# Six-step sums, the high channels' y as two time halves on 128 rows, and a new order of TensorE's slots in a selective-scan kernel

**Profiler page.** How to read it: one execution, slowest core, us unless ns; L and a number is a source line. 1 busy time by engine, 2 the same in 40 slices (tenths; PEclk the granted TensorE clock), 3 DMA queues, 4 the chain that set the end, 5 groups by cost and what they waited for, 6 DMA issues and landing times.

```text
span 11901.9 us, 500467 instructions
## 1 busy us (share of the span) xinstructions
PE 9752.2 (82%) x224288; PEld 5219.9 (44%) x224288; DVE 8643.2 (73%) x8404; ACT 6499.6 (55%) x9893; POOL 7880.6 (66%) x4027
## 2 busy tenths in 40 slices
PE   7888888888888888888888888888887888888887
PEld 3444344443444434444344443444434444344443
DVE  4878658886588865888567885688856888568885
ACT  4555545555455554555455555555545555455554
POOL 3777637776477754777547775577745777457774
PEclk9989889898989989999898998899988999888998
DMA  3444224442244422444234451344413444134541
GB/s 93 132 132 133 76 71 132 132 135 74 74 135 134 136 65 80 134 133 138 60 88 132 132 139 54 95 134 139 132 44 102 134 132 137 39 104 132 138 134 36
DMA packets 853330, 1301.52 MB, mean 109 GB/s; under 512 B 517231, under 2 KB 518800, under 8 KB 785148
## 3 DMA queue, kind: packets, MB, share of 16 engines
q1 hardware_dynamic: 752892, 1135.15, 34.0%
q10 hardware_dynamic: 98304, 134.35, 4.4%
HBM read 832.67 MB, written 33.55 MB: 73 GB/s over the span
## 4 chain that ended last, share of the span: by engine, by line
PE 57%; issue 15%; DVE 10%; ACT 9%; POOL 5%; SPq 1%; ACTq 1%; DMA 1%; POOLq 1%; DVEq 0%
PE ps L1026 24%; PE ps L1049 17%; DVE arena L1398 7%; PE ps L944 5%; ACT arena L681 5%; PE ps L969 3%; PE ps L974 2%; ACT L625 2%; PE ps L996 2%; POOL arena L494 2%; ACT arena L625 1%; POOL arena L511 1%; SPq L408 1%; POOL arena L519 1%; PE ps L985 1%
## 5 line engine op out<-in xcount | busy, mean ns | idle before, releaser
L1398 DVE TENSOR_TENSOR_SCAN arena<-arena,ps 128x512 f32<-128x512 f32 x6144 | 7279.3, 1251 | 928.7 <-PE ps L1026 750.2
L494 POOL TENSOR_TENSOR arena<-arena 128x1024 f32<-128x1024 f32 x3072 | 6658.3, 2180 | 1924.3 <-DVE arena L1398 1438.3
L681 ACT ACTIVATE arena<-arena,negA 128x512 f32<-128x512 f32 x6144 | 3931.7, 712 | 2690.6 <-PE ps L1049 2248.8
L1026 PE MATMUL ps<-arena 64*32 64x128 f32 x196608 | 4065.1, 297 | 1617.5 <-DVE arena L1398 934.0
L1026 PEld LDWEIGHTS ps<-arena 64*32 64x32 f32 x196608 | 3182.6, 112 | 3232.9 <-issue 3201.8
L1049 PE MATMUL ps<-arena,gather 128*32 128x512 f32 x12288 | 2352.3, 652 | 76.2 <-issue 49.1
L479 POOL TENSOR_TENSOR arena<-arena,u_hi 128x512 f32<-128x512 f32 x256 | 326.4, 1275 | 928.6 <-ACT arena L625 927.7
L944 PE MATMUL ps<-arena,wconv 96*64 96x512 f32 (+1 forms) x2304 | 828.3, 625 | 23.7 <-issue 23.7
L649 ACT ACTIVATE arena<-ps 128x256 f32<-128x256 f32 (+1 forms) x512 | 250.5, 491 | 1089.9 <-PE ps L996 1044.2
L1049 PEld LDWEIGHTS ps<-arena,gather 128*32 128x32 f32 x12288 | 392.9, 114 | 932.5 <-issue 872.9
L969 PE MATMUL ps<-u_lo,xw_lo 128*128 128x512 f32 x1024 | 603.7, 672 | 66.9 <-SPq L164 47.1
(11 more groups left out here) (155 smaller groups left out, 5932.8 us busy)
## 6 DMA issues: line engine op xcount, KB each, us to landing
arena<-b_runs SPq DMA_DIRECT2D x512, 1024.0 KB, 7.1
arena<-arena SPq DMA_DIRECT2D x4096, 64.0 KB
arena<-c_rows SPq DMA_DIRECT2D x2048, 128.0 KB, 3.5
arena<-arena ACTq DMA_DIRECT2D x2048, 64.0 KB
arena<-in_x SPq DMA_DIRECT2D x128, 192.0 KB, 2.6
out_tokens<-arena SPq DMA_DIRECT2D x64, 192.0 KB, 2.4
c_rows<-arena SPq DMA_DIRECT2D x256, 32.0 KB, 3.9
b_runs<-arena SPq DMA_DIRECT2D x512, 16.0 KB
```

Of the source, the lines that this page charges most:

```text
L494: pool.tensor_tensor(ch.weighed(s)[:, :, flip], ch.span(s)[:, :, flip], c_row[:, :, flip], ALU.mult).then_inc(weighted, 1)
L681: act.activation(ch.span(s, a), delta_rep[:, g, :], ACT.Exp, scale=negA[:, ch.k, i:i + 1]).then_inc(decay_ready, 1)
L1026: mm = pe.matmul(to, du_t[ch.par][rows, k, g * CW:(g + 1) * CW], spots[rows, j, :, :], start=True, stop=True)
L1398: dve.tensor_tensor_scan(ch.span(s, a)[:, flip], ch.span(s, a)[:, flip], drive(ch.drive_in(s))[:, :, a][:, flip], before, ALU.mult, ALU.ad ...
```

**Timings so far.**

| what | before |
|---|---|
| median of 3 runs (lowest to highest) | 11887.85 us (11880.13 to 11912.28) |
| profiled execution: own time, span | 11903.69 us, 11901.9 us |
| granted TensorE clock, mean | 0.896 |
| busy: PE, DVE, POOL, ACT | 82%, 73%, 66%, 55% |
| L1398 scan, 128x512, x6144 | 1251 ns each |
| L1026 fill, x196608 | 297 ns each (they overlap), 4065.1 us busy |
| L1049 sums, x12288 | 652 ns each (they overlap), 2352.3 us busy |
| L969, L974 projection, 128x512, x1024 each | 672 and 610 ns each (the first overlaps) |
| chain that ended last | PE 57%, issue 15%, DVE 10%, ACT 9% |

**Computes.**

```python
B_SZ, H, W, D_MODEL = (8, 64, 64, 96)
D_INNER, D_STATE, DT_RANK, K = (192, 16, 6, 4)
...
xs = jnp.stack([s0, s1, s0[..., ::-1], s1[..., ::-1]], axis=1)
x_dbl = jnp.einsum('bkdl,kcd->bkcl', xs, x_proj_weight)
dts, Bs, Cs = jnp.split(x_dbl, [DT_RANK, DT_RANK + D_STATE], axis=2)
dts = jnp.einsum('bkrl,kdr->bkdl', dts, dt_projs_weight)
delta = jax.nn.softplus(dts + dt_projs_bias[None, :, :, None])
A = -jnp.exp(A_logs).reshape(K, D_INNER, D_STATE)
...
def step(hst, inp):
    u_t, d_t, B_t, C_t = inp
    hst = hst * jnp.exp(d_t[..., None] * A) + (d_t * u_t)[..., None] * B_t[:, :, None, :]
    return (hst, jnp.einsum('bkdn,bkn->bkd', hst, C_t))
...
ys = jnp.moveaxis(yL, 0, -1) + Dk[None, :, :, None] * xs
```

**Modification.** The sums become two batches of six steps. In banks 6 and 7 a group's sum takes 32 rows; the two high groups (4 and 5) are now summed as two time halves of 256 columns each, the first on rows 0 to 63 and the second on rows 64 to 127 of bank 7. The turned B, which had rows 64 to 127, moves to columns 256 to 319 of that bank, on all 128 rows. The first batch of a chunk is summed in slots 7 and 8, the second in slot 3 of the next chunk, both calls together and ahead of `turn_b`. The second matmul pair of the projection is split over slots 1 and 2, with the fill of step 4 between its halves; the fills of steps 5, 6 and 7 stand together in slot 4, behind sums and `turn_b`. VectorE takes y in three instructions in place of two, between the scans of step 6. ScalarE's softplus, `save_bt` and `load_delta` move by a slot or two.

```diff
--- before.py
+++ after.py
@@ -194,7 +194,7 @@
         du = [cv(T) for _ in range(2)]
         bc_raw = cv(T)
         t_l = [cv(T) for _ in range(2)]
-        b_t = cv(2 * NB * NS).rearrange("p (h i n) -> p h i n", h=2, n=RUN)
+        b_t = cv(NB * NS).rearrange("p (i n) -> p i n", n=RUN)
         hst = [cv(2 * TILE).rearrange("p (a t) -> p a t", t=TILE) for _ in range(NSTEP)]
         zeros = arena[:, ARENA - FLEN // P:ARENA]
 
@@ -267,10 +267,10 @@
             return bank(SMALL)[0:rows, at:at + cols]
 
         Y_BANK, PAIRS = 6, 3
-        SUM_SLOTS = {6: (0, 0), 8: (0, 1), 9: (1, 0), 11: (1, 1), NSTEP + 3: (2, 0), NSTEP + 4: (2, 1)}
+        SUM_SLOTS = {7: (0, 0), 8: (0, 1)}
+        TURNED_B = slice(HALF, HALF + NB * NS)
 
         GROUPS = (4, 5, 0, 1, 2, 3) * NPR
-        BT_ROWS = slice(DHI, P)
 
         def drive(i):
 
@@ -381,7 +381,7 @@
                     wait_apart(sp, bt_saved, ch.n(1, 1))
                     for h in range(2):
                         spots = bass.AP(f_dram[par].tensor, f_dram[par].offset + h * FLEN, [[TROW + RUN, TB], [PITCH, NPR * NB], [1, RUN]])
-                        sp.dma_start(spots, b_t[BT_ROWS, h, :, :]).then_inc(b_written, 16)
+                        sp.dma_start(spots, b_t[h * TB:(h + 1) * TB, :, :]).then_inc(b_written, 16)
 
                     def load_b(pr):
                         if not ch.first:
@@ -638,7 +638,7 @@
                     act.wait_ge(b_turned, ch.n(1, 1))
                     if not ch.first:
                         act.wait_ge(b_written, ch.n(16 * 2, 0))
-                    act.activation(b_t[BT_ROWS], bank(Y_BANK + 1)[BT_ROWS, 0:2 * NB * NS].rearrange("p (h i n) -> p h i n", h=2, n=RUN), ACT.Copy).then_inc(bt_saved, 1)
+                    act.activation(b_t, bank(Y_BANK + 1)[:, TURNED_B].rearrange("p (i n) -> p i n", n=RUN), ACT.Copy).then_inc(bt_saved, 1)
 
                 def save_du(ch, v):
 
@@ -673,7 +673,7 @@
 
                     pr, g = s // NG, GROUPS[s]
                     if not ch.first:
-                        act.wait_ge(summed, ch.n(3, s // 4 - 2))
+                        act.wait_ge(summed, ch.n(NPR, s // NG + 1 - NPR))
                     if pr == 0:
                         act.wait_ge(delta_loaded[g // 2], ch.n(32 * NJ, 32 * NJ))
                     for a in range(2):
@@ -693,13 +693,14 @@
                             decays(ch, s + AHEAD)
                         elif nx:
                             decays(nx, s + AHEAD - NSTEP)
-                        if nx and s == 3:
+                        if nx and s == 2:
                             softplus(nx, 0)
                             softplus(nx, 1)
-                        if nx and s == 4:
+                        if nx and s == 3:
                             save_bt(nx)
+                        if nx and s == 5:
                             load_delta(nx, 4)
-                        if nx and s == 5:
+                        if nx and s == 7:
                             load_delta(nx, 5)
 
                 chunks(act, b, body, pre)
@@ -979,9 +980,9 @@
                     if not ch.first:
                         wait_apart(pe, bt_saved, ch.n(1, 0))
                     r = slice(ch.d0, ch.d0 + NS)
-                    for h in range(2):
-                        for k in range(NB):
-                            to = bank(Y_BANK + 1)[BT_ROWS, h * NB * NS:(h + 1) * NB * NS].rearrange("p (q k n) -> p q k n", k=NB, n=RUN)[:, :, k, :]
+                    for k in range(NB):
+                        for h in range(2):
+                            to = bank(Y_BANK + 1)[h * TB:(h + 1) * TB, TURNED_B].rearrange("p (q k n) -> p q k n", k=NB, n=RUN)[:, :, k, :]
                             mm = pe.matmul(to, bc_raw[r, steps(h, k)], ident[r, ch.d0:ch.d0 + NS].rearrange("p (q n) -> p q n", n=RUN), start=True, stop=True)
                     mm.then_inc(b_turned, 1)
 
@@ -1038,16 +1039,22 @@
                     fill(ch, 1)
                     fill(ch, 2)
 
-                def sum_states(ch, batch, a):
-
-                    if batch == 0 and a == 0 and not ch.first:
-                        pe.wait_ge(y_saved, ch.n(2, 0))
-                    pe.wait_ge(weighted, ch.n(NSTEP, 4 * batch + 4))
-                    for s in range(4 * batch, 4 * batch + 4):
+                def sum_states(ch, batch, a, nx=None):
+
+                    if batch == 0 and a == 0:
+                        pe.wait_ge(bt_saved, (nx or ch).n(1, 1))
+                        if not ch.first:
+                            wait_apart(pe, y_saved, ch.n(3, 0))
+                    pe.wait_ge(weighted, ch.n(NSTEP, NG * (batch + 1)))
+                    first, last = batch == 0 and a == 0, batch == NPR - 1 and a == 1
+                    for s in range(NG * batch, NG * (batch + 1)):
                         g = GROUPS[s]
-                        bk, row = (Y_BANK, CW * g) if g < 4 else (Y_BANK + 1, CW * (g - 4))
-                        mm = pe.matmul(bank(bk)[row:row + CW, :], gather[:, :], ch.weighed(s, a),
-                                       start=(s < NG and a == 0), stop=(s >= NG and a == 1))
+                        if g < 4:
+                            mm = pe.matmul(bank(Y_BANK)[g * CW:(g + 1) * CW, :], gather[:, :], ch.weighed(s, a), start=first, stop=last)
+                        else:
+                            for h in range(2):
+                                row = h * DHI + (g - 4) * CW
+                                mm = pe.matmul(bank(Y_BANK + 1)[row:row + CW, 0:HALF], gather[:, :], ch.weighed(s, a)[:, h * HALF:(h + 1) * HALF], start=first, stop=last)
                     if a == 1:
                         mm.then_inc(summed, 1)
 
@@ -1064,12 +1071,17 @@
                             fill(ch, s + 2)
                         if s == 1 and nx:
                             project_lo(nx, 1)
+                        if s == 2 and nx:
                             project_hi(nx, 1)
-                        if s == 2 and nx:
+                        if s == 3 and not ch.first:
+                            sum_states(before, NPR - 1, 0)
+                            sum_states(before, NPR - 1, 1)
+                        if s == 3 and nx:
                             turn_b(nx)
-                        if s == 3:
+                        if s == 4:
                             fill(ch, 5, nx)
-                        if 3 <= s < 7:
+                            fill(ch, 6)
+                        if 4 <= s < 7:
                             fill(ch, s + 3)
                         if s == 7 and nx:
                             turn_du(nx, 0)
@@ -1082,12 +1094,10 @@
                         if s == 11 and nx:
                             fill(nx, 2)
                         if s in SUM_SLOTS:
-                            sum_states(ch, *SUM_SLOTS[s])
-                        if not ch.first and s + NSTEP in SUM_SLOTS:
-                            sum_states(before, *SUM_SLOTS[s + NSTEP])
+                            sum_states(ch, *SUM_SLOTS[s], nx)
                     if nx is None:
-                        sum_states(ch, 2, 0)
-                        sum_states(ch, 2, 1)
+                        sum_states(ch, NPR - 1, 0)
+                        sum_states(ch, NPR - 1, 1)
 
                 chunks(pe, b, body, pre)
                 rendezvous(pe, b, 1)
@@ -1367,22 +1377,28 @@
 
             def image(b, f):
 
-                def add_sums(ch):
+                def add_sums(ch, turned=None):
 
                     cols = bass.ds(ch.t0, T)
-                    r, low = slice(ch.r0, ch.r0 + DHI), slice(0, DHI)
-                    lo, hi = (y_d[:, cols], y_a[:, cols])[ch.dir], y_hi[r, cols]
-                    dve.wait_ge(summed, ch.n(3, 3))
+                    r = slice(ch.r0, ch.r0 + DHI)
+                    lo = (y_d[:, cols], y_a[:, cols])[ch.dir]
+                    halves = [(bank(Y_BANK + 1)[h * DHI:(h + 1) * DHI, 0:HALF], bass.ds(ch.t0 + h * HALF, HALF)) for h in range(2)]
+                    dve.wait_ge(summed, ch.n(NPR, NPR))
+                    if turned:
+                        dve.wait_ge(bt_saved, turned.n(1, 1))
                     if ch.kk == 0:
                         dve.scalar_tensor_tensor(lo, u_lo[:, 0, cols], dsum[:, 0:1], bank(Y_BANK), ALU.mult, ALU.add).then_inc(y_saved, 1)
-                        dve.scalar_tensor_tensor(hi, u_hi[r, cols], dsum[r, 1:2], bank(Y_BANK + 1)[low, :], ALU.mult, ALU.add).then_inc(y_saved, 1)
+                        for part, at in halves:
+                            dve.scalar_tensor_tensor(y_hi[r, at], u_hi[r, at], dsum[r, 1:2], part, ALU.mult, ALU.add).then_inc(y_saved, 1)
                     elif ch.kk == 2:
                         dve.tensor_copy(lo, bank(Y_BANK)).then_inc(y_saved, 1)
-                        dve.tensor_copy(hi, bank(Y_BANK + 1)[low, :]).then_inc(y_saved, 1)
+                        for part, at in halves:
+                            dve.tensor_copy(y_hi[r, at], part).then_inc(y_saved, 1)
```

(9 more changed lines are left out.)

**Outcome.** Faster: a run takes 2.8% less time than it did.

The changed kernel takes 11561.19 us (median of four runs, 11549.17 to 11577.78) against 11890.38 us: ratio 0.9722, 95% interval 0.9703 to 0.9741, faster by 329 us or 1.29 us for each of the 256 chunks. The forecast was 11,690 us, 200 us less than before, with a range of 11,480 to 11,900.

A forecast was written before the change was run, and what follows sets the result against it. VectorE, busy some 30 of 37.1 us per chunk, was taken to idle nearly only for TensorE. Shorter sums, less a new wait at step 5, were counted as 0.8 us per chunk, 205 us in all: 11,690 us, range 11,480 to 11,900.

The forecast's parts named there:

- the main cause: Scan stage, sum calls: shorter sums take 2.1 us of TensorE off each chunk, some 540 us over 256 chunks.
- one step had the wrong sign: Slots 1 and 2, split projection: the fill of step 4 comes 1 us earlier, so its wait shrinks.
- The wait ahead of y goes and a new one comes: VectorE: the 3.9 us wait for sums goes; a new wait of about 2.6 to 3 us comes at step 5.
- The run of TensorE's work that makes this wait: From scan 2 to step 5's fill: 7.5 us of TensorE work against 4.9 us of scans 3 and 4.
- the strongest way to a slower kernel: Sum slot late at low clock, delaying ScalarE's step 6 decays: 0.8 us lost per chunk, 12,090 us; slower: 0.12.
- The waits for the other fills shrink by a part: Other fills: waits shrink as slots 9 and 11 lose their sums and step 4's fill comes earlier; no separate size.
- VectorE's third instruction: Taking y on VectorE: the added instruction costs 0.1 to 0.2 us.
- The fill of step 4 comes 1 us earlier: TensorE's fill of step 4: 1 us earlier, given as a reason that waits for the other fills shrink.
- the prediction's own sum: Whole scan stage, all terms together: 0.8 us gained per chunk, 205 us in all.

**Why the prediction held, and which of its steps did not.**

The forecast was a gain of 200 us with a range of 11,480 to 11,900 us; the kernel went from 11890.38 to 11561.19 us, a gain of 329 us (ratio 0.9722). The direction, the range and the main cause were right; the size was short by two fifths, and one step had the wrong sign.

**The main cause is TensorE time taken out of the sums, in places where VectorE waits for TensorE.** With the new order kept but the half sums of each call issued twice (sums busy for 1.8 us more per chunk), the kernel took 11859.14 us, ratio 0.9953: of 2.8% only 0.5% was left. The prediction took 2.1 us per chunk out of TensorE from the durations of calls on two and on four groups of rows (1.91 and 1.07 us), with 1.5 us for a new call. The trace has 1.32 us for a new call at full clock, from start to start, and the sums' busy time fell from 2352.3 to 1817.6 us, 2.1 us per chunk as forecast; TensorE as a whole was busy for 485 us less, 1.9 us per chunk. The Trainium skill, in "TensorEngine Tiling (Array Packing)", section "Tiling Modes", says that tiles of the array operate independently, so that matmuls on different ones run in parallel. By that rule four sums on four groups of 32 PSUM rows pass in about the time of one, and the traces agree: 1.07 us for four on four groups, 1.91 us for four on two, and 1.05 us for two on two (the old order with two of the four left out).

**The wait ahead of y goes and a new one comes: right.** The prediction let 3.9 us of waiting for the sums disappear and a wait of 2.6 to 3 us appear at step 5, whose fill now stands behind the sums and the turned B. Measured: 3.91 us gone, and 2.98 us at step 5, where 0.56 us had been. The run of TensorE's work that makes this wait was counted at 7.5 us from the end of scan 2 to the end of step 5's fill; in chunks without pauses and at full clock scan 5 starts 7.15 us after scan 2. One term of it was too large for a reason that the prediction did not name: the turned B took 0.64 us and not 1.10. In the change its small matmuls alternate between the two halves of bank 7's rows, where all of them wrote rows 64 to 127 before; no run put that back, so why it is shorter and what this gave the kernel are open. When the sums were put behind the fills of steps 5 and 6 instead, the kernel took 12168.87 us (ratio 1.0212): the wait passed to ScalarE's decays of step 6, which need those sums, and the scan of step 6 waited 3.16 us. So late decays, which the prediction named as the strongest way to a slower kernel, are a real mechanism, but not in the changed kernel's order: there step 6 waits 0.01 us.

**"The waits for the other fills shrink by a part": mis-sized, and one of them grew.** The prediction counted 0.8 us per chunk in all. Its named terms (3.9 us gone, 2.6 to 3 us come, 0.1 to 0.2 us for VectorE's third instruction) already give 0.7 to 1.2 us, so the count left next to nothing for the other fills. VectorE's idle time fell by 1.74 us between 300 and 1,200 us of the span (7.15 to 5.41), the period by 1.45 us, and the whole run by 1.29 us per chunk. Steps 3, 4 and 11 gave 0.24, 0.09 and 0.38 us. But step 10 went from 0.93 to 1.46 us: its fill now stands behind both the turned `du`, which must wait for scan 7, and a sum call that used to come before that. With sums added to that call and the next one, step 10 waited 2.27 us, so it does hang on the sums in front of its fill. All other fills together thus gave 0.25 us. The larger miss is at step 5: the net was 2.42 us, not the 2.6 to 3 us that were set against y, because 0.56 us of waiting had been there before. Taking y in three instructions cost 0.15 us (1.34 to 1.49 us from its start to the next scan), as forecast. With these terms the sum comes to 1.6 us (3.91 - 2.42 + 0.25 - 0.15), near the 1.45 us of the period. That the measured time lies within the range is in part luck: the range was 420 us wide, and the split of the projection, booked as a small help, cost 180 us. Without it the kernel took 11402.80 us, below the range.

**"The fill of step 4 comes 1 us earlier": true of the fill, wrong as a gain.** The prediction booked the split of the second projection as a help. With the projection whole in slot 1 again the kernel took 11402.80 us, ratio 0.9572 against 0.9722: the split costs about 180 us. VectorE's wait at step 4 is about the same either way (0.47 and 0.53 us), but its wait at step 5 is 2.98 us with the split and 1.97 us without. What ends last there is TensorE's run of work up to the fill of step 5. The split leaves TensorE waiting for scan 2 with half a projection still to do, and does that half behind the fill: from the fill of step 3 to that of step 5 takes 9.27 us, and 8.13 us with the projection whole. About 0.4 us of this are longer pauses that the trace calls issue (idle time in which TensorE waited for nothing that the trace shows). In chunks without any pause and at full clock the two differ by only 0.25 us there (7.86 and 7.61 us) and the waits at step 5 by 0.41 us (2.36 and 1.95 us). So the order itself is shown for less than half of the loss; the rest goes with more pauses and a lower clock in this stretch, whose cause is open.

**Where the time stands counts, and the prediction's own sum was not enough to see it.** In the old order, with the sums of steps 0 and 1 left out (the sums busy for 500 us less, nearly what the change saves), the kernel took 11747.07 us, 168 us less: VectorE's wait ahead of y stayed (3.91 and 3.86 us), since the shortened calls stood elsewhere. In the new order added half sums cost 1.43 us per chunk when all of them (1.73 us) stood in front of the fill of step 5 (11961.94 us), and 0.99 us when all of them (1.96 us) stood in the calls behind the turned `du` (11844.68 us). The gain of 329 us is thus more than that of short sums in the old order (168 us) and of the new order with long sums (56 us) together; the two comparisons do not put the work in the same slots, so the rest isn't shared out further.

**What to carry to other kernels.**

- When small matmuls are summed on column groups of the array, deal them so that every call has all groups in use, and cut the odd ones in halves along time to fill the last round; then ask in which slot the saved time stands.
- Find, for each wait of the engine that sets the pace, the whole run of the other engine's work that ends it. A piece moved from before one buffer's fill to behind it gains nothing if the run up to a later fill ends the longer wait, as here, where it cost 180 us; and work that is ready should stand where its engine would wait anyway.
- A wait that disappears at one step is to be followed to the next: here 3.91 us ahead of y became 2.42 us more at step 5 and 0.53 us more at step 10.

**What the runs showed that was not expected.**

- TensorE pauses inside a fill with nothing that the trace shows it to wait for. These pauses total 503.1 us on the fills of the kernel before and 733.4 us on those of the kernel after (735.8 us with the projection whole), though the kernel after is faster; a pause was 2.06 us long in the fill of step 4 that starts at 460.26 us. The number of TensorE's instructions does not order them: the kernel with every half sum issued twice has 236,576 matmul records and 663.6 us of them, the kernel after 228,384 and 733.4 us, and the old order with sums left out 222,240 and 611.0 us. What brings them was not found.
- The granted clock of the whole run fell a little with the change, from 0.896 to 0.883, and was 0.873 in the slowest kernel (sums behind the fills). Before, in the stretch from 606 to 611 us, it was 0.50, the lower of the two levels, and there one call of the first batch took 3.63 us in place of 1.91.
